# A recurrence kernel whose division moves from VectorE's reciprocal to a seed and a cubic correction

## The edit

The division is no longer a VectorE reciprocal. ScalarE reads the denominator's bits as an integer and takes Exp of a scaled, shifted value, which gives a rough reciprocal (`seed`). VectorE multiplies denominator and seed (`t`); a cubic in `t` corrects the seed. The cubic is factored: GpSimd multiplies the numerator by the seed, VectorE multiplies it by `t` less the real root, ScalarE squares `t` less the pair's centre, and VectorE adds a constant to the square and multiplies. The factor `osc` moves into the product's input: ScalarE scales `kb` by it. In the batches the units run in five steps at three points of each shared step rather than in 14 turns of two parts.

The diff, cut:

```diff
 def products(n, par, load=True):
     ...
+    pool.wait_ge(scaled, n + 1)
     nc.gpsimd.tensor_tensor(ekv[:, :], ek[par][:, :], kb[par][:, :], ALU.mult).then_inc(kv, 1)
     ...
+def seed_num(n):
+    pool.wait_ge(num, n + 1)
+    pool.wait_ge(seeded, n + 1)
+    nc.gpsimd.tensor_tensor(fwd[:, :], fwd[:, :], seed[:, :], ALU.mult).then_inc(seeded_num, 1)
     ...
 for n in range(NW // 2):                    # GpSimd, units 0 to 15
     products(n, n % 2)
     add_den(n, n % 2)
     add_num(n)
     clamp(n + 1, (n + 1) % 2)
+    seed_num(n)
     ...
     elif k == 2:                            # GpSimd, slots of layer 0
         add_num(n)
+        seed_num(n)
+    elif k == 3:
         clamp(n + 1, (n + 1) % 2)
     ...
 def exps(n, par):                           # ScalarE
     ...
+    nc.scalar.activation(kb[par][:, :], kb[par][:, :], ACT.Copy, scale=flat_osc[:, ds(n, 1)]).then_inc(scaled, 1)
+def make_seed(n):
+    act.wait_ge(den_ok, n + 1)
+    nc.scalar.activation(seed[:, :], rec[:, :].bitcast(i32), ACT.Exp, bias=seed_bias[:, :], scale=SEED_SCALE).then_inc(seeded, 1)
+def square(n):
+    act.wait_ge(t_known, n + 1)
+    nc.scalar.activation(bwd[:, 0:T], rec[:, :], ACT.Square, bias=centre[:, :]).then_inc(squared, 1)
+def wkv_point(l, b, q):
+    n, step = unit_at(l, b, q)
+    if step == 2:
+        make_seed(n)
+        if n + 1 < NW:
+            exps(n + 1, (n + 1) % 2)
+    if step == 3:
+        square(n)
     ...
-WKV_LINKS = 5                               # VectorE
+WKV_LINKS = 3
     ...
-elif part in (5, 6):
-    if part == 5:
-        dve.wait_ge(den, n + 1)
-        link(nc.vector.tensor_scalar(rec[:, :], rec[:, :], 1e-8, None, ALU.max))
-    half = slice((part - 5) * T // 2, (part - 4) * T // 2)
-    link(nc.vector.reciprocal(rec[:, half], rec[:, half]))
-else:
-    dve.wait_ge(num, n + 1)
-    nc.vector.scalar_tensor_tensor(flat_ratio[:, ds(q * T, T)], fwd[:, :], osc_n, rec[:, :],
-                                   ALU.mult, ALU.mult).then_inc(wkv, 1)
+elif part == 5:
+    dve.wait_ge(den, n + 1)
+    nc.vector.tensor_scalar(rec[:, :], rec[:, :], 1e-8, None, ALU.max).then_inc(den_ok, 1)
+elif part == 6:
+    dve.wait_ge(seeded, n + 1)
+    nc.vector.tensor_tensor(rec[:, :], rec[:, :], seed[:, :], ALU.mult).then_inc(t_known, 1)
+elif part == 7:
+    dve.wait_ge(t_known, n + 1)
+    dve.wait_ge(seeded_num, n + 1)
+    link(nc.vector.scalar_tensor_tensor(fwd[:, :], rec[:, :], REAL_ROOT, fwd[:, :], ALU.subtract, ALU.mult))
+else:
+    dve.wait_ge(squared, n + 1)
+    nc.vector.scalar_tensor_tensor(flat_ratio[:, ds(q * T, T)], bwd[:, 0:T], RISE, fwd[:, :],
+                                   ALU.add, ALU.mult).then_inc(wkv, 1)
     ...
+POINTS, STEPS = 21, ((1,), (2, 3), (4, 5), (6,), (7, 8))   # parts of a unit at five points of a batch
     ...
-quarter = (dict(mid=(1,), end=(2,)), dict(mid=(3,), end=(4,)), dict(mid=(5,)), dict(mid=(6,), end=(7,)))
+quarter = (dict(mid=(1,), end=(2,)), dict(mid=(3,), end=(4,)), dict(mid=(5,), end=(6,)), dict(end=(7, 8)))
```

More of the change, by code:

```diff
@@ L18 @@
 from contextlib import ExitStack
+import math
 import numpy as np
@@ L47, with unit_at @@
 E30 = float(np.float32(np.exp(np.float32(30.0))))
+BITS = 2.0 ** 23
+CURVE = 1.0 / math.log(2.0) * 2.0 ** (1.0 - 1.0 / math.log(2.0))
+SEED_SCALE = -math.log(2.0) / BITS
+SEED_BIAS = 127.0 * math.log(2.0) - 0.5 * math.log(CURVE)
+T_LO, T_HI = CURVE ** -0.5, CURVE ** 0.5
+T_MID, T_HALF = (T_LO + T_HI) / 2, (T_HI - T_LO) / 2
+CUBIC = np.polynomial.Chebyshev([0, 0, 0, 0, 1], domain=[T_LO, T_HI]).convert(kind=np.polynomial.Polynomial, domain=[-1, 1]).coef
+CUBIC = -CUBIC[1:] / CUBIC[0]
+FACTOR = -float(CUBIC[3])
+ROOTS = np.polynomial.polynomial.polyroots(CUBIC)
+REAL_ROOT = float(max(ROOTS, key=lambda r: r.real).real)
+PAIR = min(ROOTS, key=lambda r: r.real)
+CENTRE, RISE = float(PAIR.real), float(PAIR.imag) ** 2
+POINTS, STEPS = 21, ((1,), (2, 3), (4, 5), (6,), (7, 8))
+def unit_at(l, b, q):
+    count = C if l == 0 else (*LATE, 0)[b]
+    first = b * C + C if l == 0 else NW - sum(LATE[b:])
+    if b == B - 1 or not 0 <= q < POINTS:
+        return None, None
+    stride = POINTS // count
+    return (first + q // stride, q % stride) if q // stride < count and q % stride < len(STEPS) else (None, None)
 def build(nc, x, kt, cond, wdec, ub, gates, bias, scale1, wts, out):
@@ L97, in build @@
         rec = sb("rec", [P, T])
+        seed_bias, centre = sb("seed_bias", [P, 1]), sb("centre", [P, 1])
         condb = ekv[:, :].rearrange("p (b n) -> p b n", b=B)
@@ L114, in build @@
         rA, rB, rC, rD = sb("rA", [P, D]), fwd, rec, bTs
-        zrow = rA
+        seed, zrow = rA, yb[1]
         oh = [ekv, eukv]
@@ L189, in build @@
         den, num = sem("den"), sem("num")
+        scaled, osc_known = sem("scaled"), sem("osc_known")
+        den_ok, seeded = sem("den_ok"), sem("seeded")
+        t_known, squared = sem("t_known"), sem("squared")
+        seeded_num = sem("seeded_num")
         wkv = sem("wkv")
@@ L433, in _ @@
                 pool.sem_inc(raw_landed, 1)
+        flat_osc = osc[:, :, :, :].rearrange("p l b c -> p (l b c)")
         @block.scalar
@@ L444, in exps @@
                 nc.scalar.activation(euk[par][:, :], kb[par][:, :], ACT.Exp, bias=ul[:, ds(n, 1)]).then_inc(exp_u, 1)
+                if isinstance(n, int) and n == 0:
+                    act.wait_ge(consts, 1)
+                    act.wait_ge(osc_known, 1)
+                nc.scalar.activation(kb[par][:, :], kb[par][:, :], ACT.Copy, scale=flat_osc[:, ds(n, 1)]).then_inc(scaled, 1)
[13 more added lines that the diff above has]
+                    square(n)
             def part(l, kind, t, j, q):
@@ L460, in part @@
                         act.wait_ge(y_out, 16 * SLOTS[0])
+                    elif t == 1:
+                        act.wait_ge(spare_zero, 48)
                     nc.scalar.activation(btok[par][:, :], XT[:, :], ACT.Copy).then_inc(xT_sb, 1)
@@ L528, in _ @@
                 exps(n, n)
+            make_seed(0)
+            square(0)
             for l in range(LAYERS):
@@ L541, in _ @@
                     exps(2, 0)
+                    make_seed(1)
+                    square(1)
                     for t in range(2):
@@ L546, in _ @@
                     exps(3, 1)
+                    make_seed(2)
+                    square(2)
                     for t in range(2, 4):
@@ L550, in _ @@
                     exps(4, 0)
+                    make_seed(3)
+                    square(3)
                 split_tile(l, 0, 0)
@@ L565, in batch @@
                         split_g(u)
+                        wkv_point(l, b, 3 * k - 1)
                         if k in (0, 2, 4):
@@ L572, in batch @@
                             tanh(u + 1, (k + 1) % 2)
+                        wkv_point(l, b, 3 * k)
                         for kind, j, q in (todo[1:] if k == 7 else todo):
                             part(l, kind, b * 4 + (j if kind == "fin" else 4 + j), j, q)
[L575 to L579, removed]
+                        wkv_point(l, b, 3 * k + 1)
                         if last and k == 0:
@@ L605, in _, with slot @@
                 tanh(u0, 0)
-                def slot(s, par, up=True, ahead=True, first=False):
+                def slot(s, par, up=True, ahead=True, first=False, seeds=None, squares=None):
                     here = changed(s)
@@ L614, in slot @@
                         tanh(s + (u0 + 1), 1 - par)
+                    if seeds is not None:
+                        make_seed(seeds)
+                    if squares is not None:
+                        square(squares)
+                    if up:
                         split_w(l, s + 1, UP_PIECES[:1], next_one)
@@ L628, in _ @@
                         for k in range(8):
-                            slot(i * 8 + (2 + k), k % 2)
+                            n = i * 2 + (NW // 2 + k // 4)
+                            slot(i * 8 + (2 + k), k % 2, seeds=n if k % 4 == 2 else None, squares=n if k % 4 == 3 else None)
                             if k % 4 == 0:
@@ L632, in _ @@
                     for k in range(4):
-                        slot(2 + 8 * SLOT_ROUNDS + k, k % 2)
+                        n = NW // 2 + SLOT_UNITS - 1
+                        slot(2 + 8 * SLOT_ROUNDS + k, k % 2, seeds=n if k == 2 else None, squares=n if k == 3 else None)
                         if k == 0:
@@ L669, in _ @@
             flat_dec = dec[:, :, :, :].rearrange("p l b c -> p (l b c)")
-            flat_osc = osc[:, :, :, :].rearrange("p l b c -> p (l b c)")
-            WKV_LINKS = 5
+            WKV_LINKS = 3
             def wkv_part(n, par, q, part):
-                dec_n, osc_n = flat_dec[:, ds(n, 1)], flat_osc[:, ds(n, 1)]
+                dec_n = flat_dec[:, ds(n, 1)]
                 if part in (1, 3):
@@ L777, in route_scores @@
                 if l == 0:
-                    dve.wait_ge(spare_zero, 48)
                     nc.vector.tensor_copy(rA[:, 0:n], LG[:, 0:n]).then_inc(rt_dve, 1)
@@ L932, in _ @@
```

(24 more changed lines are left out.)

## What the kernel has to compute

```python
ek  = exp(min(k, 30)); ekv = ek * v          # k and v are the same array here
df, db = forward and backward scan of ek  with decay   # a = a * decay + ek_t
nf, nb = forward and backward scan of ekv with decay
euk = exp(min(u + k, 30))
num = nf + nb - ekv + euk * v
den = df + db - ek  + euk
base = sigmoid(x) * (num / max(den, 1e-8)) * (0.8 + 0.2 * tf)
x = x + shared_ffn(base) + routed_experts(base)        # layer 0: 8 experts, layer 1: 14, top 2
```

## The kernel as it stood

| | |
|---|---|
| time before, median of 3 | 1434.63 us (1434.5 to 1439.52) |
| profiled execution: its own time / its span | 1427.0 us / 1425.2 us |
| busy: PE / DVE / ACT / POOL | 1104.3 / 954.0 / 444.6 / 590.0 us |
| share of the span: PE / DVE / ACT / POOL | 77% / 67% / 31% / 41% |
| mean granted TensorE clock | 0.895 of full speed |

### Its profile

How to read it: one execution, slowest core, us unless ns; L and a number is a source line. 1 busy time by engine, 2 the same in 40 slices (tenths; PEclk the granted TensorE clock), 3 DMA queues, 4 the chain that set the end, 5 groups by cost and what they waited for, 6 DMA issues and landing times.

```text
span 1425.2 us, 21381 instructions
## 1 busy us (share of the span) xinstructions
PE 1104.3 (77%) x6029; PEld 1002.9 (70%) x6030; DVE 954.0 (67%) x1201; ACT 444.6 (31%) x718; POOL 590.0 (41%) x412
## 2 busy tenths in 40 slices
PE   0077878878969888878826989997868898999761
PEld 0076867768858877767715889886768788998750
DVE  7979797984747766777783968665845545334651
ACT  3112222221133432343342222221134544334451
POOL 6745454540017666646651533210023434334442
PEclk9999898988989999989956999998989999999885
DMA  6301111111255534364635111011155766445773
GB/s 203 117 30 37 45 45 37 37 33 43 78 178 134 142 68 75 69 183 74 187 59 203 45 45 45 31 38 37 54 199 131 224 154 184 78 84 129 224 199 45
DMA packets 49427, 143.32 MB, mean 101 GB/s; under 512 B 7216, under 2 KB 7216, under 8 KB 49328
## 3 DMA queue, kind: packets, MB, share of 16 engines
q0 software_dynamic: 21824, 53.49, 18.8%
q1 hardware_dynamic: 27504, 88.73, 18.1%
HBM read 102.09 MB, written 40.11 MB: 100 GB/s over the span
## 4 chain that ended last, share of the span: by engine, by line
PE 48%; DVE 29%; issue 9%; DMA 5%; DVEq 4%; ACT 2%; ACTq 1%; POOL 1%; SPq 0%; POOLq 0%
PE h L1102 10%; PE h L1103 9%; PE h L1104 9%; DVE rec L699 5%; DVE bwd L687 5%; PE Y L1122 4%; PE Y L1118 4%; PE Y L1119 4%; DVE fwd L686 3%; DMA out_x<-yb,slot_i 3%; DMA x_d<-yb,slot_i 2%; DVE w_lo L737 2%; PE GT L1110 2%; PE LG L1090 2%; DVE rec L697 2%
## 5 line engine op out<-in xcount | busy, mean ns | idle before, releaser
L1102 PE MATMUL h<-w_hi,xTh 128*128 128x352 f32 x1112 | 401.0, 361 | 66.6 <-DVE w_lo L751 31.4
L1103 PE MATMUL h<-w_lo,xTh 128*128 128x352 f32 x1112 | 385.3, 346 | 0.0
L1104 PE MATMUL h<-w_hi,xTl 128*128 128x352 f32 x1112 | 383.7, 345 | 0.0
L1102 PEld LDWEIGHTS h<-w_hi,xTh 128*128 128x128 f32 x1112 | 233.6, 210 | 77.9 <-issue 69.0
L1103 PEld LDWEIGHTS h<-w_lo,xTh 128*128 128x128 f32 x1112 | 234.0, 210 | 0.0
L1104 PEld LDWEIGHTS h<-w_hi,xTl 128*128 128x128 f32 x1112 | 231.6, 208 | 0.0
L385 POOL DMA_INDIRECT bTs<-base_d,slot_i x86 | 111.1, 1292 | 208.5 <-DVE slot_i L927 180.3
L395 POOL DMA_INDIRECT out_x<-yb,slot_i x46 | 87.8, 1909 | 213.6 <-ACT yb L496 183.2
L732 DVE TENSOR_TENSOR gTl<-GT,gTh 128x384 fp32r<-128x384 f32 x150 | 83.4, 556 | 136.9 <-ACT gTh L478 135.4
L1118 PE MATMUL Y<-w_hi,gTh 128*128 128x512 f32 x417 | 170.1, 408 | 3.0 <-ACT gTh L478 2.4
L1119 PE MATMUL Y<-w_lo,gTh 128*128 128x512 f32 x417 | 164.4, 394 | 0.0
(11 more groups left out here) (161 smaller groups left out, 1677.6 us busy)
## 6 DMA issues: line engine op xcount, KB each, us to landing
raw<-in_wts SPq DMA_DIRECT2D x56, 704.0 KB, 5.3
raw<-in_wts SPq DMA_DIRECT2D x28, 768.0 KB, 6.7
kb<-in_kt POOLq DMA_DIRECT2D x32, 256.0 KB, 3.0
base_d<-yb SPq DMA_DIRECT2D x32, 256.0 KB, 2.0
xacc<-in_x SPq DMA_DIRECT2D x16, 256.0 KB, 6.7
x_d<-xacc SPq DMA_DIRECT2D x16, 256.0 KB, 2.0
xacc<-x_d SPq DMA_DIRECT2D x16, 256.0 KB, 9.6
out_x<-xacc SPq DMA_DIRECT2D x16, 256.0 KB, 2.0
```

Of the source, the lines that this page charges most:

```text
L1102: nc.tensor.matmul(ps_[par][:, 0:F], hi, w_hi[:, at:at + F], start=(c == 0), stop=False)
L1103: nc.tensor.matmul(ps_[par][:, 0:F], hi, w_lo[:, at:at + F], start=False, stop=False)
L1104: last = nc.tensor.matmul(ps_[par][:, 0:F], lo, w_hi[:, at:at + F], start=False, stop=(c == C - 1))
```

## A guess before measuring

The prediction took VectorE to set the pace where the change acts. From 1434.6 us it took 28 us of gain in 28 units and added 11 us of loss in the first four: 1418 us, range 1398 to 1438 us.

## On the chip

New time over old: 1.023, so slower.

The changed kernel takes 1467.46 us (median of 4, 1465.69 to 1472.32) against 1437.08 us: the ratio is 1.023, with a 95% interval from 1.0203 to 1.0256. It is slower by about 30 us.

The account below looks back on a forecast made before the run.

Parts of the forecast that it names:

- The four units ahead of the first batch lose 11 us: First four units: GpSimd makes numerator times seed behind the next unit's two clamps, costing 2.8 us per unit, 11 us.
- The other 28 units gain 28 us: Remaining units: 2.0 us spared each, 58% on the chain, 32 us at most, 28 us kept after TensorE and new waits.
- The strongest way to the other side, 1442 us: Layer 0's batches, twelve units: clamps await late exponentials, so 2.8 us loss per unit replaces 1.2 us gain; about 1442 us.
- About 2 us less VectorE time per unit are worth 28 us: VectorE, each unit: loses 3.50 us, gains two passes of 0.75 us, about 2.0 us left; 28 us over 28 units.

Follow-up runs that it names:

- all three moves: Changed kernel with GpSimd's product ahead of the clamps, the tile split ahead of the second point, and exponentials two points ahead: 1406.7 us, ratio 0.9815 against the kernel before.

## Review

### Why the prediction was wrong

The main cause: the division no longer ran on one engine, and the orders in which the other engines serve it were set so that VectorE waited longer than the time it had been spared. VectorE's busy time fell by 48.6 us (954.0 to 905.4), and VectorE stood idle for 57.9 us for one instruction, GpSimd's product of numerator and seed, because GpSimd ran the two clamps of the next unit ahead of it. With that product moved ahead of the clamps, the time went from 1467.46 to 1438.58 us, which is nearly all of the 30 us lost. That the kernel did not become faster by this alone has a second cause, the later split of the next tile, taken up below.

Point by point:

- **The four units ahead of the first batch lose 11 us.** Right in size and in its main mechanism. The forecast read off GpSimd's order that the product comes behind two clamps, so that a unit ends 2.8 us later; the first finished tile came 12.3 us later (75.6 to 87.9 us). The closeness is in part luck: with the product ahead of the clamps only 7.2 us of it went (80.7 us), where the forecast's own terms leave no loss at all (the sum at 38.06 us, twice 1.38 us and two passes of 0.75 us end at 42.3 us, against 42.7 us before). The other 5.1 us belong to the remaining hand-offs, which it had not priced there: with all three moves, the reciprocal put back into these four units brought the first tile to 73.9 us, from 80.5 us.
- **The other 28 units gain 28 us.** This is the step that failed: 32 us less 4 us for new waits. Measured, the rest of the program lost 26.4 us (38.7 between the spans less 12.3). The order that was read off GpSimd's queue for the first four units holds in the 19 units of the batches too, and VectorE waited there for 57.9 - 17.5 = 40.4 us (27.0 us in layer 0, 13.4 us in layer 1). The 4 us had been meant for TensorE taking over in places and for waits on seed and square; VectorE's wait for the seed came to 6.3 us, so what was missed was the wait for the product. The forecast had put that only into its strongest way to the other side.
- **The strongest way to the other side, 1442 us.** The forecast allowed that in the 12 units of layer 0's batches the product might come late too, because the clamps ahead of it wait for late exponentials. It named the right product and the wrong reason. The clamps waited for exponentials 4.1 us in those units, and with the exponentials earlier the kernel took 1469.4 us. The clamps did not come late, they stood ahead in a queue. The Trainium skill says in "PSUM — Partial Sum Buffer", section "Engine vs sequencer instructions", that the queues of ScalarE, VectorE and GpSimd are strict FIFO; the trace agrees: in each of the 12 units the product starts within 0.1 us of the second clamp's end. The sum was wrong as well: 2.8 us of loss in place of 1.2 us of gain is 4.0 us per unit, 48 us in 12 units and 1466 us, and not 12 x 2. That 1466 us lies near the measured 1467.46 us is luck, as the 19 units' wait, the late split and the gain in the slots are not what that sum adds up.
- **The placement in five steps was not priced at all.** The change also moved the units' parts in the batches to three points of each shared step. The forecast looked at the division and not at the second of these points, which now stood between the gate and the split of the next tile. In layer 0's first three batches TensorE's wait for that split went from 0.4 to 15.0 us. With the reciprocal kept and only the five steps put in, the kernel took 1450.05 us, a loss of 0.9%; with the split ahead again 1438.99 us.
- **About 2 us less VectorE time per unit are worth 28 us.** A worth of that size appears once the waits are gone, but it is not shown to be the seed's alone. With the product ahead of the clamps, the split ahead of the second point and the exponentials earlier, the seed kernel took 1406.7 us; the same five steps and split with the reciprocal took 1438.99 us, and the kernel before, timed with the former, 1434.39 us. The 32 us between the first two hold the seed and the exponentials' place together, and VectorE's busy time differs between them by 1.45 us per unit (956.1 and 909.7 us) rather than 2.0: the two new passes took 1.08 and 0.98 us there, not the 0.75 us they were priced at. The slots of layer 0 alone, where no product stood behind a clamp in the changed kernel, show some 10 us: with the reciprocal put back into these nine units the time rose from 1406.7 to 1418.51 us.

What stays open: the three moves' shares depend on the order in which they are made (29, 20 and 12 us in the order product, split, exponentials; 29, 6 and none alone), the last of them is 12 us by the medians and 8 us by the ratios to the kernel before, the seed's worth was not separated from the exponentials' place, and the 6.6 us that the reciprocal gives back ahead of the first tile did not show in the whole time.

### What to carry to other kernels

When work leaves a busy engine for two others, price the place of the new instruction in each queue and not only its length: look at what stands ahead of it in every loop that serves it, and put what the busy engine waits for ahead of what is only needed in the next round. When a change also moves the old work to other points, price the move by itself, by what now starts later behind it. And remove waits together before judging one: here a move that gave nothing alone gave some 8 to 12 us behind two others.

### What the hardware showed beside that

VectorE's passes over two tensors grew longer when GpSimd ran beside them. The fused pass before the last took 0.69 us in the changed kernel where GpSimd had just finished, and 1.13 us with the product ahead of the clamps, where a clamp ran beside it; the timeline of that kernel at unit 1 shows it:

```profile
42.29 1.48 POOL L377 TENSOR_SCALAR ek<-ek 128x512 f32<-128x512 f32 x1
42.31 1.13 DVE L786 SCALAR_TENSOR_TENSOR fwd<-rec,fwd 128x512 f32<-128x512 f32 x1 [1.24 <-POOL fwd L412]
```

The scans show it too, in unit 1 of the kernel before:

```profile
31.82 1.19 DVE L687 TENSOR_TENSOR_SCAN bwd<-dec,ek 128x512 f32<-128x512 f32 x1
...
33.83 1.22 DVE L686 TENSOR_TENSOR_SCAN fwd<-dec,ekv 128x512 f32<-128x512 f32 x1
33.96 2.16 POOL L365 TENSOR_TENSOR rec<-rec,euk 128x512 f32<-128x512 f32 x1 [4.09 <-DVE rec L691]
34.98 2.22 DVE L687 TENSOR_TENSOR_SCAN bwd<-dec,ekv 128x512 f32<-128x512 f32 x1
```

A scan took 1.19 us with nothing on GpSimd. The next one, which began before GpSimd's sum of the denominator, took 1.22 us, and the sum beside it 2.16 us (1.29 us for the same sum without a scan beside it, at 90 us). The one after that began while the sum ran and took 2.22 us. The mean of this last scan rose from 1551 to 1939 ns with the change, and the placement did that, not the division: with the reciprocal kept and only the five steps put in it is 1942 ns. The five steps run both scans of `ekv` right behind the pass that sets the sum free; 23 of the 32 then take over 2 us, against 11 before.

```profile
L687 DVE TENSOR_TENSOR_SCAN bwd<-dec,ekv 128x512 f32<-128x512 f32 x32 | 49.6, 1551 | 0.0
...
L698 DVE TENSOR_TENSOR_SCAN bwd<-dec,ekv 128x512 f32<-128x512 f32 x32 | 62.1, 1942 | 0.0
```

The first line is from the kernel before, the second from the reciprocal in five steps. The Trainium skill states in "SBUF — State Buffer", section "Who interferes with whom", that a VectorE instruction with two inputs in SBUF contends with a GpSimd instruction that reads SBUF. The trace agrees: 0.69 us became 1.13 us beside a clamp.
